# Weight staging moved from slots 0 and 1 of a ten-slot ring to slots 8 and 9

### What does this kernel compute?

```python
def attn(x, ema, ...):                   # x is layernorm(x), 4 x 4096 x 1024
    out = gelu(x)
    out_norm = normalize(out, -1)
    ema_sim = einsum('btd,d->bt', out_norm, ema_norm)
    sim_mat = einsum('btd,bsd->bts', out_norm, out_norm)
    seq_sim = max(where(s < t, sim_mat, -2), axis=-1)   # ema_sim at t = 0
    novelty = exp(-tau * (w * seq_sim + (1 - w) * ema_sim))
    return out * (1 - alpha + alpha * novelty)

def ffn(x, weight, gate_w, lora_U, lora_V):   # 1024 -> 1024, 8 experts of rank 16
    gate = softmax(x @ gate_w.T)
    t = einsum('nh,erh->ner', x, lora_U)
    return x @ weight.T + einsum('ne,eor,ner->no', gate, lora_V, t) / 16

x = x + attn(layernorm(x), ...)
x = x + ffn(layernorm(x), ...)
```

### What does the change do?

Every use of slots 0 and 1 by the staging becomes slots 8 and 9, in the addresses as well as in the tokens. Nothing else is edited, and the scheduler orders the streams anew from the new dependencies.

```diff
--- before.py
+++ after.py
@@ -289,7 +289,7 @@
 
     wstage = xbuf
     emarow = ztile[0:1, 0, :]
-    escr = xbuf[0:1, 0, :]
+    escr = xbuf[0:1, 8, :]
     embf = ktok[0:1, 0, :]
     gwbf = ktok[0:8, 1, :]
 
@@ -305,8 +305,8 @@
          reads=[("ident",)], writes=[("identf",)], cost=200.0)
     p.op("scalar", lambda e: e.dma_start(srow[:, 0:4], scald), writes=[("srow",)], dma=True)
     p.op("scalar", lambda e: e.dma_start(emarow, emad), writes=[("zt", 0)], dma=True)
-    p.op("scalar", lambda e: e.dma_start(wstage[0:8, 1, :], gwd),
-         writes=[("xbuf", 1)], dma=True)
+    p.op("scalar", lambda e: e.dma_start(wstage[0:8, 9, :], gwd),
+         writes=[("xbuf", 9)], dma=True)
 
     p.default_bonus = 60000.0
     p.op("scalar", lambda e: e.activation(crow[:, 4:5], srow[:, 0:1], AF.Exp),
@@ -345,7 +345,7 @@
 
     p.op("scalar", lambda e: e.activation(escr, emarow, AF.Square,
                                           accum_out=tiny[:, 0:1]),
-         reads=[("zt", 0)], writes=[("xbuf", 0), ("tiny",)])
+         reads=[("zt", 0)], writes=[("xbuf", 8), ("tiny",)])
     p.op("vector", lambda e: e.tensor_scalar(tiny[:, 0:1], tiny[:, 0:1], 1e-24, None, ALU.max),
          reads=[("tiny",)], writes=[("tiny",)])
     p.op("scalar", lambda e: e.activation(tiny[:, 1:2], tiny[:, 0:1], AF.Ln),
@@ -364,8 +364,8 @@
     p.op("vector", lambda e: e.tensor_copy(emaf[:, :], psE[:, 0:8]),
          reads=[tE], writes=[("emaf",)])
 
-    p.op("vector", lambda e: e.tensor_copy(gwbf, wstage[0:8, 1, :]),
-         reads=[("xbuf", 1)], writes=[("ktok", 1)])
+    p.op("vector", lambda e: e.tensor_copy(gwbf, wstage[0:8, 9, :]),
+         reads=[("xbuf", 9)], writes=[("ktok", 1)])
     psG, tG = psalloc("big")
     fns = []
     for c in range(NCHUNK):
@@ -381,21 +381,21 @@
     p.default_bonus = 0.0
     for c in range(NCHUNK):
         p.op("scalar", lambda e, c=c: e.dma_start(
-            wstage[:, c % 2, :], wtd[c * 128:(c + 1) * 128, :]),
-            writes=[("xbuf", c % 2)], dma=True, cost=2500.0)
-        p.op("vector", lambda e, c=c: e.tensor_copy(wTb[:, c, :], wstage[:, c % 2, :]),
-             reads=[("xbuf", c % 2)], writes=[("wTb",)], cost=600.0)
+            wstage[:, 8 + c % 2, :], wtd[c * 128:(c + 1) * 128, :]),
+            writes=[("xbuf", 8 + c % 2)], dma=True, cost=2500.0)
+        p.op("vector", lambda e, c=c: e.tensor_copy(wTb[:, c, :], wstage[:, 8 + c % 2, :]),
+             reads=[("xbuf", 8 + c % 2)], writes=[("wTb",)], cost=600.0)
     p.op("scalar", lambda e: e.dma_start(
-        wstage[:, 0, :].rearrange("p (c j) -> p c j", c=8),
+        wstage[:, 8, :].rearrange("p (c j) -> p c j", c=8),
         utd.rearrange("(c q) j -> q c j", q=128)),
-        writes=[("xbuf", 0)], dma=True)
+        writes=[("xbuf", 8)], dma=True)
     p.op("vector", lambda e: e.tensor_copy(
-        uTb[:, :, :], wstage[:, 0, :].rearrange("p (c j) -> p c j", c=8)),
-        reads=[("xbuf", 0)], writes=[("uTb",)])
-    p.op("scalar", lambda e: e.dma_start(wstage[:, 1, :], vpd),
-         writes=[("xbuf", 1)], dma=True)
-    p.op("vector", lambda e: e.tensor_scalar(vPb[:, :], wstage[:, 1, :], 0.0625, None, ALU.mult),
-         reads=[("xbuf", 1)], writes=[("vPb",)])
+        uTb[:, :, :], wstage[:, 8, :].rearrange("p (c j) -> p c j", c=8)),
+        reads=[("xbuf", 8)], writes=[("uTb",)])
+    p.op("scalar", lambda e: e.dma_start(wstage[:, 9, :], vpd),
+         writes=[("xbuf", 9)], dma=True)
+    p.op("vector", lambda e: e.tensor_scalar(vPb[:, :], wstage[:, 9, :], 0.0625, None, ALU.mult),
+         reads=[("xbuf", 9)], writes=[("vPb",)])
 
     order = []
     for j in range(NSLOT):
```

### What did one profiled run look like?

The page is one execution under the profiler, slowest core; times in us unless marked ns, Lnnn a source line. Parts: engine busy times, 40 slices in busy tenths (PEclk is TensorE's granted clock), DMA queues, the critical chain, the costliest instruction groups (busy, mean ns, idle before and its releaser), DMA issues.

```text
span 369.9 us, 5528 instructions; the slowest of 8 cores (362.9 to 369.9 us)
## 1 busy us (share of the span) xinstructions
PE 237.1 (64%) x1762; PEld 132.3 (36%) x1762; DVE 235.4 (64%) x537; ACT 148.1 (40%) x252; POOL 60.4 (16%) x38
## 2 busy tenths in 40 slices
PE   0000000245758758959978987978997687899891
PEld 0000000144434434525434454535444343455450
DVE  0232267785749863964854756487887878879352
ACT  2100008776476482193381075014344344443410
POOL 0000000635062624306206024300000000000000
PEclk9999999999698999989999999999999999999997
DMA  7965520245115230331322140703330112203422
GB/s 218 301 220 175 142 95 0 75 152 176 52 46 183 90 116 24 116 113 39 97 93 61 52 116 1 216 12 115 114 115 0 64 53 115 113 38 150 157 111 119
DMA packets 11664, 39.30 MB, mean 106 GB/s; under 512 B 1259, under 2 KB 2283, under 8 KB 11636
## 3 DMA queue, kind: packets, MB, share of 16 engines
q1 hardware_dynamic: 6528, 25.17, 20.0%
q10 hardware_dynamic: 5108, 13.78, 11.7%
HBM read 30.55 MB, written 8.39 MB: 105 GB/s over the span
## 4 chain that ended last, share of the span: by engine, by line
PE 35%; DVE 19%; ACT 16%; issue 13%; DMA 13%; POOL 2%; DVEq 1%; ACTq 1%; POOLq 0%; SPq 0%
PE ps L515 13%; PE ps L692 7%; PE ps L695 7%; ACT xbuf L430 5%; DMA xbuf<-wt 4%; PE ps L463 3%; DMA xbuf<-x 3%; DVE st L419 3%; ACT h L430 3%; ACT L430 3%; PE ps L686 2%; DVE st L418 2%; DVE colbuf L536 2%; PE ps L665 2%; DVE kT L469 2%
## 5 line engine op out<-in xcount | busy, mean ns | idle before, releaser
L515 PE MATMUL ps<-kT 128*128 128x512 bf16 (+3 forms) x640 | 134.2, 362 | 13.4 <-ACT kT L473 5.6
L515 PEld LDWEIGHTS ps<-kT 128*128 128x128 bf16 x640 | 53.1, 101 | 58.4 <-issue 19.5
L463 PE MATMUL ps<-identb,ktok 128*128 128x128 bf16 x256 | 22.7, 241 | 78.8 <-POOL ktok L454 52.4
L536 DVE TENSOR_REDUCE colbuf<-ps 128x1 f32<-128x512 f32 (+3 forms) x80 | 47.5, 602 | 17.1 <-PE ps L522 10.1
L454 POOL TENSOR_TENSOR ktok<-h,inv 128x1024 bf16<-128x1024 f32 x16 | 30.3, 1893 | 138.4 <-ACT rtmp L553 80.3
L692 PE MATMUL ps<-wTb,kT 128*128 128x512 bf16 x128 | 48.5, 379 | 0.3 <-DVE colbuf L536 0.3
L695 PE MATMUL ps<-wTb,kT 128*128 128x512 bf16 x128 | 48.5, 379 | 0.0
L463 PEld LDWEIGHTS ps<-identb,ktok 128*128 128x128 bf16 x256 | 17.7, 108 | 82.9 <-issue 81.7
L473 ACT CAST kT<-ps 128x512 bf16<-128x512 f32 x32 | 18.6, 580 | 68.6 <-PE ps L463 63.5
L469 DVE CAST kT<-ps 128x512 bf16<-128x512 f32 x32 | 21.9, 683 | 24.1 <-PE ps L463 24.0
L454 POOL TENSOR_TENSOR ktok<-xbuf,inv 128x1024 bf16<-128x1024 f32 x16 | 30.3, 1892 | 35.3 <-PE ps L463 35.3
(11 more groups left out here) (98 smaller groups left out, 302.7 us busy)
## 6 DMA issues: line engine op xcount, KB each, us to landing
xbuf<-x SPq DMA_DIRECT2D x16, 1024.0 KB, 6.0
xbuf<-x ACTq DMA_DIRECT2D x8, 1024.0 KB, 6.2
y<-h SPq DMA_DIRECT2D x8, 1024.0 KB, 4.1
xbuf<-wt ACTq DMA_DIRECT2D x8, 512.0 KB, 4.1
xbuf<-ut ACTq DMA_DIRECT2D x1, 512.0 KB
xbuf<-vp ACTq DMA_DIRECT2D x1, 512.0 KB
xbuf<-gw ACTq DMA_DIRECT2D x1, 32.0 KB
identb<-ident ACTq DMA_DIRECT2D x1, 32.0 KB, 6.8
```

Source lines behind the costliest of these rows:

```text
L463: fns.append(lambda e, c=c, ps=ps: e.matmul(ps[:, (c % 4) * 128:(c % 4) * 128 + 128], ktok[:, buf, c * 128:(c + 1) * 128], ident[:, :], st ...
L515: fns.append(lambda e, c=c, pt=pts[bi], off=off, W=W, iswin=iswin: e.matmul(pt[:, 0:W], kT[:, c, 128 * m:128 * m + 128], kT[:, c, off:off ...
L536: p.op("vector", lambda e, pt=pts[bi], W=W, ci=cb_idx: e.reduce_max(colbuf[:, cbuf, ci:ci + 1], pt[:, 0:W], axis=AX), reads=[ptoks[bi]], w ...
```

### What were the times without the change?

| | before |
|---|---|
| median of 3 runs (lowest to highest) | 372.29 us (371.24 to 372.74) |
| the profiled execution, its own time | 371.74 us |
| its span, slowest core | 369.9 us |
| PE busy | 237.1 us (64%) |
| VectorE busy | 235.4 us (64%) |
| ScalarE busy | 148.1 us (40%) |
| GpSimd busy | 60.4 us (16%) |
| read from HBM, written | 30.55 MB, 8.39 MB |

### What did the forecast say?

The weight chain bounds group 2: chain end 49 us, x load 5.1 to 6, statistics about 3, rstd and shift 1, so ready at about 59 instead of 85 us; 372.3 - 26 = 346 us, range 337 to 357.

### Faster or slower?

Faster: a run takes 3.2% less time than it did.

The change makes the kernel faster, by less than half of what was forecast: 360.98 us (358.74 to 361.56, ten runs) against 372.49 us, a ratio of 0.9684 with a 95% interval of 0.9659 to 0.9709. 346 us had been predicted, 337 at the lowest and 357 at the highest. Two single executions further down (386.35 and 378.75 us) fell in a slow state, in which the cores of one die show a lower granted clock, and every median here is taken without them.

A forecast was written before the change was run, and what follows sets the result against it.

The forecast's parts named there:

- The first 49 us were a wait: Start of kernel: slots 0 and 1 load only after vP's cast at 43.26 us; first statistics start at 49.33 us.
- The wait moves to the third group: Group 2: the load of slots 8 and 9, its first half, now waits for vP; shift before at 84.97 us.
- No work is removed: Whole kernel: the change removes no work and moves no bytes.
- a lead won at the third group reaches the end whole: After group 2's shift: later stretches keep their work, so nearly all of the 26 us should reach the end.
- the end of the weight chain: Before group 2's x load: 43.3 + 0.7 us as before, plus an estimated 5 us, giving 49 us.
- the way to the other side: Weight staging: ten steps slip 3 us each, slots 8 and 9 load at 74 us, time 372 us or above; slower 0.03.
- A second term: Group 2 after its x load: four statistics and aggregation about 3 us, rstd and shift 1 us.
- The rival: Key groups, from the off-ring follow-ups: engines hold the pace, group 2 ready at 70 or 72 us or later; no chance given.

### Why was the prediction wrong?

It named the right mechanism and the right direction. Four steps held. The first 49 us were a wait for the two slots that staged the weights: with other slots there, the first key group's shift (the last value that its Gelus need) is ready at 30.7 us and not at 55.6. The wait moves to the third group (group 2), whose first tiles use the slots that now stage. No work is removed: PE is busy for 237.4 us against 237.1. And a lead won at the third group reaches the end whole: from its shift to the end it was 284.9 us before and 284.1 us after, and 283 to 287 us in five of the six edited kernels.

The step that failed is the size of one term, the end of the weight chain: the ten weight loads with their casts, behind which the moved slots can first be loaded with x. The prediction took the 43.3 us of the kernel before, added "an estimated 5 us" for standing in the streams of ScalarE and VectorE, and had the third group ready at 59 us, 26 us earlier. The last weight was cast at 62.4 us, 19.1 us later than before, and the third group was ready at 77.0 us, 8.0 us earlier. **That is the main cause of the small gain.** The chain has ten steps over two slots: a load that ScalarE issues, a cast on VectorE, and only then the load after next. Before, nothing stood between them. Afterwards both streams hold the first groups' work as well, and a fixed order makes each step wait for whatever stands ahead: the first cast for eight statistics (25.6 us instead of 19.1), later loads for Gelus and for the function-table loads of ScalarE, 1.28 us each. That made the issue of the last load 12.9 us later. The prediction did describe this coupling, as the way to the other side at 3 us a step; it was a certain cost and not an alternative, at about 1.3 us a step.

The other 6.2 us, seen on the slowest core and five more, were not in the prediction at all. Because the first groups finish early, their slots are reloaded early, 1 MB each, at 48.5 and 53.5 us, beside the last two weight loads; the last of these took 11.4 us from issue to cast against 5.2. With those reloads held back it was 5.2 us again. That saved almost nothing in time (359.9 us against 361.0), since three x loads then went out together and the reloaded slots, needed by the same group, came last.

A second term was too small as well: from its first statistics after the x load to its shift the third group took 7.6 us and not 4, since six half-tile statistics and the copies into kT of the group before it stand there in VectorE's order. The chain ended 14 us later than forecast and this step took nearly 4 us more, together the 18 us between 59 and 77.

What proves the chain the cause: with only its last two loads staged elsewhere, the x load went out at 48.5 us instead of 63.3, the third group was ready at 64.1 us, and the kernel took 351.7 us. There the x load went out when the prediction had it (49 us), and the time was still 5.7 us above 346: of the miss of 15 us the late chain has about 9 us, and the rest lies elsewhere, above all in work of the first two groups that stands ahead of the third in VectorE's order (its first statistics came at 55.3 us, with no wait for x). With the whole chain off the ring the third group was ready at 55.2 us, 29.0 us after the first. This is the pace that the engines set: it was 29.4 us before, and 29.4 us when all staging stood first in the order. The rival, that the engines would take the lead back anyway, falls with that.

Nor was it enough to order the chain better. Raised a little in the order, it ended at 54.7 us, but its last load still went out at 51.4 us, the first group was ready 4.2 us later and the kernel took 358.3 us. Put wholly first, its last load went out at 41.8 us, it ended at 46.8 us and the kernel took 369.0 us: nearly everything that the change had won is lost, because the first group waits on the same two streams. With all staging off the ring the kernel took 351.8 us and not the 341 us to which a rest of 285 us leads; its weights had slid to 168 to 199 us, between work of the late groups. With their loads and casts left out it took 342.7 us, so 9 us were the price of that staging. How low a kernel can get that stages all weights early and outside the ring wasn't tried.

### What carries over to other kernels?

Moving a wait to a later buffer doesn't keep the chain behind that wait at its old length: if its loads and casts are issued from streams that now hold real work, count its steps and add to each what will stand ahead of it in the order. Ask as well what the earlier start triggers, here reloads of 1 MB beside the last weights. Then compare one milestone (the first group that depends on the moved wait) before and after; its shift carried to the end here within 2 us whenever nothing new was put behind it. And a load that nobody needs soon is not free where its cast stands in the stream of a busy engine: staging moved to 170 us cost 9 us.

### What did the runs show of the hardware?

The cores of one execution differ more than one would read from the slowest. In the profile after, the eight cores end at 348.5 to 361.1 us. From the third group's shift to the end they fall into two bands, 277 to 278 us (cores 0, 2, 4, 5) and 284 us (cores 1, 3, 6, 7). From 120 to 160 us the granted clock goes with it, 1.00 on the four cores of the shorter band and 0.91 on the others; its mean over the span doesn't (0.950 on core 2, 0.970 on core 3). Busy time by stretch (PE, PEld, DVE, ACT, POOL, PEclk, DMA share, GB/s), of core 0 and then of core 3:

```profile
120.00:160.00 40.00, 34.27 (x252) 18.74 (x250) 29.34 (x64) 16.98 (x27) 13.59 (x8) 1.00 0.30 106
```

```profile
120.00:160.00 40.00, 30.77 (x207) 15.90 (x206) 23.81 (x49) 21.52 (x31) 10.22 (x6) 0.91 0.23 79
```

A mean of 0.91 is a time at 1.2 GHz within a stretch at 2.4 GHz otherwise. The clock fell behind pauses of PE: on core 3 PE was busy for 1.41 of the 4 us from 124 us on, and the mean clock of the next 4 us was 0.62; it was busy for 1.36 us of the 4 from 152 us on, with 0.87 in them and 0.70 in the next 4. On core 0 it stayed at 1.00 from 120 to 160 us. The time is that of the slowest core, so it takes the longer band as soon as one core is in it; a rest of 284.9 us before belongs to that band as well, and comparing it with a core of the shorter band after the change would have shown 7 us that the change didn't bring. Whether the clock is a cause of the bands or follows from what PE was given is not settled by these runs.
